# Gate logits in four column groups, and down weights issued ahead of up weights, in a two-layer gated attention and mixture-of-experts kernel

### What is the reference?

```python
x = x + tanh(g_xattn[0]) * _L0_xattn_ref(_layernorm(x), ctx, ...)      # x: (8, 256, 512)
x = x + tanh(g_ffn[0])   * _L0_ffn_ref(_layernorm(x), gate_weight, gate_up_proj, down_proj, similarity)
x = x + tanh(g_xattn[1]) * _L1_xattn_ref(_layernorm(x), ctx, mask)
x = x + tanh(g_ffn[1])   * _L1_ffn_ref(_layernorm(x), gate_w, w1, b1, w2, b2, shared_w1, ...)

def _moe_forward(...):                    # _L0_ffn: 32 experts, 8 chosen, d_ff 192
    router_logits = x @ gate_weight.T     # (2048, 512) @ (512, 32)
    top 8 of softmax; the last 4 may be rerouted to one of the first 4 by similarity
    for each expert: y += (silu(g) * u) @ wd.T * combine    # g, u = split(x @ wgu.T)

def _L1_ffn_ref(...):                     # 8 experts, 2 chosen, hidden 256, and a shared expert
    logits = xf @ gate_w                  # (2048, 512) @ (512, 8)
    routed  = sum of the 2 chosen gates * (gelu(xf @ w1 + b1) @ w2 + b2)
    shared  = gelu(xf @ shared_w1 + shared_b1) @ shared_w2 + shared_b2
```

### What does the change do?

The four chunks of the gate matmul go to four column groups of the array, each with its own 32 partitions of one PSUM bank (`tile_position=(0, c * 32)`), instead of accumulating. ScalarE copies all 128 partitions. The transposition back becomes a float32 matmul against a matrix `fold` with `fold[c * 32 + e, e] = 1`, which adds the four chunks while it turns them. The second gate is padded with zeros to 32 columns. GpSimd builds `fold` and the zeros at the start, and SyncE's loads behind the gates wait for that. Apart from this, in both mixtures the reload of an expert's down weights is issued ahead of the reload of the next expert's up weights.

```diff
-        gate1_sb = sb("gate1_sb", [P, KC, E1])
+        gate1_sb = sb("gate1_sb", [P, KC, E0])
+        fold = sb("fold", [P, E0])
...
-        lgT = [t[0:E0].rearrange("p c q -> p (c q)") for t in (XE, hT)]
+        lgT = [t[:].rearrange("p c q -> p (c q)") for t in (XE, hT)]
...
-            sp.dma_start(gate1_sb[:], gate1).then_inc(routing_in, 16)
-            sp.wait_ge(const_ok, 4)
+            sp.wait_ge(const_ok, 8)
+            sp.dma_start(gate1_sb[:, :, 0:E1], gate1).then_inc(routing_in, 16)
...
+                        next_down(e, b, done(e), at(i, 32 * parts, (16 * b + 32) * parts))
                         next_up(e + 1, slot, done(e + 1), at(i, 32, 16 * b + 48))
-                        next_down(e, b, done(e), at(i, 32 * parts, (16 * b + 32) * parts))
                 e = n_experts - 4
+                next_down(e, 0, done(e), 16 * parts * (e + 2))
                 next_up(e + 1, 1, done(e + 1), 16 * (e + 3))
-                next_down(e, 0, done(e), 16 * parts * (e + 2))
...
+            pool.memset(gate1_sb[:], 0.0).then_inc(const_ok, 1)
+            pool.memset(fold[:], 0.0).then_inc(const_ok, 1)
+            for c in range(KC):
+                pool.wait_ge(const_ok, 9 + c)
+                pool.affine_select(out=fold[:], in_=fold[:], compare_op=ALU.not_equal, fill=1.0, base=-c * E0,
+                                   pattern=[[-1, E0]], channel_multiplier=1).then_inc(const_ok, 1)
...
-                    act.activation(lgT[q % 2][0:E, :], bank[6][0:E, :], ACT.Copy).then_inc(logitsT_ok, 1)
+                    act.activation(lgT[q % 2], bank[6][:], ACT.Copy).then_inc(logitsT_ok, 1)
...
                     for c in range(KC):
-                        mm = pe.matmul(bank[6][0:E, :], gate[:, c, :], xt_of(q)[:, c, :],
-                                       start=(c == 0), stop=(c == KC - 1))
+                        mm = pe.matmul(bank[6][c * E0:(c + 1) * E0, :], gate[:, c, :], xt_of(q)[:, c, :],
+                                       start=True, stop=True, tile_position=(0, c * E0))
...
                     for j in range(4):
-                        mm = pe.transpose(bank[LG_BANKS[m][q % 2]][:, j * E:(j + 1) * E],
-                                          lgT[q % 2][0:E, j * P:(j + 1) * P], ident[0:E, 0:E])
+                        mm = pe.matmul(bank[LG_BANKS[m][q % 2]][:, j * E:(j + 1) * E],
+                                       lgT[q % 2][:, j * P:(j + 1) * P], fold[:, 0:E], start=True, stop=True)
```

More of the change, by code:

```diff
@@ L967, in _ @@
             pe.wait_ge(routing_in, 32)
-            pe.wait_ge(const_ok, 17)
+            pe.wait_ge(const_ok, 23)
             pe.wait_ge(dve_attn1, 6 * NB + 6)
@@ L1396, in differences0 @@
                 dve.tensor_tensor(e8[:], v8[:], top.to_broadcast([P, T, TOPK]), ALU.subtract).then_inc(exp_in, 1)
-            dve.wait_ge(const_ok, 16)
+            dve.wait_ge(const_ok, 22)
             best_experts(0, E0, TOPK, hot, differences0)
```

### What does the profiler show before the change?

One profiled execution on the slowest core, in us unless ns is written; L12 is line 12 of the kernel. 1 busy time (PEld: TensorE's weight loads), 2 busy tenths in 40 slices (PEclk: granted clock), 3 DMA queues, 4 the chain that ended last, 5 costly groups with the idle time before them and its releaser, 6 DMA issues.

```text
span 1176.9 us, 16746 instructions
## 1 busy us (share of the span) xinstructions
PE 1038.7 (88%) x3776; PEld 571.2 (49%) x3777; DVE 504.1 (43%) x1322; ACT 312.4 (27%) x678; POOL 410.8 (35%) x320
## 2 busy tenths in 40 slices
PE   6999999771397999999999999759989999989995
PEld 3555555340144555555555545346634444656663
DVE  5444443779861333333333333246651230444443
ACT  3322222240142222222222222143333212222221
POOL 1000120100002454655554655454170114465553
PEclk9999999895557999999999999979999999999999
DMA  9010101220003677788796877562232123476673
GB/s 298 36 36 36 36 36 53 86 76 1 9 0 89 157 196 176 175 219 208 175 219 155 205 173 189 116 242 107 89 129 86 39 108 130 97 181 142 135 162 51
DMA packets 65084, 142.76 MB, mean 121 GB/s; under 512 B 15895, under 2 KB 16023, under 8 KB 64544
## 3 DMA queue, kind: packets, MB, share of 16 engines
q1 hardware_dynamic: 38512, 90.36, 23.0%
q0 software_dynamic: 25984, 51.56, 22.7%
q10 hardware_dynamic: 560, 0.53, 0.1%
HBM read 105.63 MB, written 47.51 MB: 130 GB/s over the span
## 4 chain that ended last, share of the span: by engine, by line
PE 71%; DMA 11%; DVE 8%; issue 4%; ACT 2%; SPq 1%; DVEq 1%; POOLq 1%; POOL 1%; ACTq 0%
PE bank L1075 16%; PE bank L875 5%; PE bank L840 5%; PE bank L1206 5%; PE bank L1196 5%; PE bank L859 5%; PE bank L1035 5%; DMA wbuf<-w_down 4%; PE bank L903 4%; PE bank L1026 4%; PE bank L1008 3%; PE bank L1040 3%; PE bank L1149 3%; PE bank L1167 3%; PE bank L848 2%
## 5 line engine op out<-in xcount | busy, mean ns | idle before, releaser
L1075 PE MATMUL bank<-wbuf,XE 128*128 x640 | 223.8, 493 | 1.1 <-ACT XE L715 1.0
L1075 PEld LDWEIGHTS bank<-wbuf,XE 128*128 128x128 f32 x640 | 116.2, 192 | 67.5 <-issue 4.1
L1585 DVE TENSOR_TENSOR hm<-bank,sg 128x192 f32<-128x192 f32 x80 | 28.6, 358 | 160.4 <-ACT sg L754 160.4
L524 POOL DMA_INDIRECT x_d<-Y,si x40 | 64.1, 1603 | 90.7 <-issue 33.7
L1035 PE MATMUL bank<-wbuf,hT 128*128 x160 | 83.3, 603 | 6.2 <-DMA wbuf<-w_down 5.5
L524 POOL DMA_INDIRECT x_d<-XL,si x40 | 64.0, 1601 | 65.4 <-DMA x_d<-Y,si 20.9
L754 ACT ACTIVATE sg<-bank 128x192 f32<-128x192 f32 x80 | 26.5, 331 | 226.8 <-PE bank L1075 226.4
L715 ACT ACTIVATE XE<-bank 128x512 f32<-128x512 f32 x116 | 68.7, 592 | 20.4 <-PE bank L903 13.0
L1075 PE MATMUL bank<-cbuf,XE 128*128 x288 | 69.1, 383 | 2.8 <-ACT XE L715 2.8
L479 POOL TENSOR_TENSOR X<-X,vbg 128x512 f32 x16 | 16.7, 1062 | 151.7 <-DVE XL L1253 142.7
L1026 PE MATMUL bank<-cbuf,hT 128*128 x144 | 68.1, 595 | 1.6 <-issue 1.6
(11 more groups left out here) (243 smaller groups left out, 1680.5 us busy)
## 6 DMA issues: line engine op xcount, KB each, us to landing
wbuf<-w_up SPq DMA_DIRECT2D x32, 768.0 KB, 6.1
cbuf<-w SPq DMA_DIRECT2D x16, 512.0 KB, 5.0
wbuf<-w_down SPq DMA_DIRECT2D x32, 192.0 KB
wbuf<-w_down SPq DMA_DIRECT2D x32, 128.0 KB
x_d<-X SPq DMA_DIRECT2D x8, 512.0 KB, 2.8
rows_d<-XL SPq DMA_DIRECT2D x4, 1024.0 KB, 6.0
cbuf<-ctx_t SPq DMA_DIRECT2D x8, 512.0 KB, 4.0
cbuf<-ctx SPq DMA_DIRECT2D x8, 512.0 KB, 3.5
```

The lines of the kernel that those rows point to most:

```text
L524: pool.indirect_dma_start(out=dest, out_offset=bass.IndirectOffsetOnAxis(ap=si[b][:, 0:1], axis=0), in_=Y[b][:], in_offset=None, bounds_ch ...
L1075: mm = pe.matmul(bank[1][:, 0:width], XE[:, c, :], place(wu, e, c), start=(c == 0), stop=(c == KC - 1))
```

### What were the times without the change?

| | before |
|---|---|
| time, median of 3 | 1186.99 us |
| time of the profiled execution | 1178.64 us |
| its span | 1176.9 us |
| TensorE matmuls busy | 1038.7 us, 88% |
| TensorE weight loads busy | 571.2 us |
| VectorE busy | 504.1 us, 43% |
| ScalarE busy | 312.4 us, 27% |
| GpSimd busy | 410.8 us, 35% |
| chain that ended last | PE 71%, DMA 11%, DVE 8%, issue 4% |
| granted TensorE clock, mean | 0.94 |

### What was expected?

TensorE was taken as the engine the rest waits for, except in the first routing, where it and VectorE take turns. Savings of 6.8 + 1 + 3 = 10.8 us from 1186.99 gave 1176 us, range 1169 to 1184.

### Did it help?

Change in run time: -1.7%.

The changed kernel takes 1167.01 us (median of 4 runs, 1165.48 to 1168.99) where the kernel before took 1186.74 us beside it (4 runs, 1185.32 to 1188.95): a ratio of 0.9833, 95% interval 0.9812 to 0.9854, faster by 19.8 us. A later comparison of the same two kernels gave 0.9864 (0.9836 to 0.9892), 16.2 us. The profiled execution of the changed kernel took 1166.9 us, a typical one; that of the kernel before took 1178.64 us, 6.7 us less than any of the four timed beside the changed kernel. So the two first traces lie only 11.7 us apart, and the first trace of before shows less of the loss than the timed runs had.

The account below looks back on a forecast made before the run.

Parts of the forecast that it names:

- the order of the weight loads: Both expert loops: down weights loaded ahead of up weights shorten TensorE's waits for down weights; taken as 3 us.
- some of the 5.5 us: Expert loop, L1035: the part of TensorE's 5.5 us of waits for down weights that the new order takes away.
- new waits on up weights: Expert loop: up weights, now behind the down weights, may bring part of the gain back as waits; 3 us left.
- the column groups in both routings: Gate matmuls of both routings in four column groups: 6.8 us saved in the second, about 1 us in the first.
- The second routing: Gate matmuls 1.4 us for 3.53, turning back 0.4 us dearer: 1.7 us per quarter, 6.8 us for the stage.
- The first routing: Only quarter 0 gains, where VectorE idled 2.14 us; quarters 1 to 3 run beside VectorE; net about 1 us.
- The strongest way to the other side: Column groups run one behind another, turning back costs 3.2 us, late up weights cancel the order's gain: 1190 us; slower 0.06.

### Why was the prediction too high?

**The main cause.** Most of the gain comes from the order of the weight loads, and I had given it 3 us. With only that order changed, the kernel ran at 0.9919 of the kernel before (0.9893 to 0.9944), 9.6 us less, and its first expert loop took 385.4 us where two profiles of the kernel before took 394.3 and 396.6 us. The direction and the mechanism of this step were right: down weights came late because 768 KB of up weights went ahead of them. With the old order and those up loads cut to 192 KB, the loop took 383.1 us, and TensorE waited for one of the 30 reloads of down weights, where it waited for ten and five of them in two profiles of the kernel before. The size was the mistake: 3 us for what measured 9.6. The prediction took "some of the 5.5 us" that the list of waits shows for L1035 as the most there was, and took off a part for new waits on up weights. Two things were wrong in that:

- The row of a wait undercounts. A tile without delay has 0.44 us from its first transposition to the first down matmul. Over the loop this step took 7.2 us more than that in the first profile, where the row says 5.5 us (5.8 us in the second, where it says 4.5). The down matmuls themselves took longer too, 1.12 us for the two passes of L1035 instead of 1.02 where they had waited: over the loop, the steps from there to the next matmuls stood 2.2 us above their usual time, against 0.5 us after the change. In these profiles the waits for gathered rows were shorter as well: the step from the up matmuls to the next tile's transpositions had 1.8 and 5.9 us above its 2.59 us in the two profiles of before, and 0.3 and 0.5 us in the two of after (with the order alone one such wait of 1.5 us was left). All steps of the loop together stood 13.7 and 16.8 us above their undisturbed times before, 3.3 and 4.5 us after. Why the gathers wait less wasn't tried by itself. The measure to forecast by would have been the loop's tiles: an undisturbed pair takes 9.42 us (389.69 to 399.11 in the timeline of before), and each pair that took longer was showing its price.

```profile
389.69 0.44 PE L1046 MATMUL bank<-ident,hm 128*128 128x128 f32 x2
...
399.11 0.44 PE L1046 MATMUL bank<-ident,hm 128*128 128x128 f32 x2
```

- The price on the up side was 0.5 us, one wait in the whole loop (1.3 us with the order changed alone). I had let it take away nearly half.

The Trainium skill, "DMA: Bandwidth & Descriptors", section "Two DMAs through the same engine are not ordered", says that descriptors within one queue of one engine start in order, though they are pipelined. The runs agree with it: of the 30 reloads of down weights behind 768 KB each, TensorE waited for 10, 5 and 4 in three profiles, and behind 192 KB each for one.

**How the terms add up.** The forecast was 10.8 us: 3 for the order, 7.8 for the column groups in both routings. Measured each by itself, the order gave 9.6 us (6.6 to 12.7) and the column groups 3.8 us (0.7 to 7.0), so one term was far too small and the other too large. Together they are 13.4 us; the whole change gave 19.8 and 16.2 us in two comparisons. By stages, with the mean of two profiles of each kernel, the first expert loop went from 395.5 to 384.3 us (11.2 less), the second routing from 57.7 to 51.5 (6.3 less), the first routing from 135.0 to 134.5, while the rest of the shared expert rose from 86.7 to 88.9 us and the second loop from 159.8 to 161.1. These five together are 14.4 us less. What the first comparison had above this is not explained.

**The second routing.** The forecast of 6.8 us took four column groups at 1.4 us for 3.53 us, and 0.4 us more per quarter for turning back by matmul. The gate matmuls took 0.99 us, better than assumed. Turning back took 0.89 us for some 0.4, as assumed, but in quarters 1 and 2 the path grew by only 0.13 us, since TensorE had been idle for 0.35 us there. So at the full clock 2.5 us were to be had in each of quarters 0 to 2 and 1.8 us in quarter 3, where the turn back is bare: 9.3 us. The stage from its first gate matmul to the shared expert's down matmuls shrank from 53.13 to 45.99 us, 7.1 us. The 2.1 us between are a low clock in quarter 0: its gate matmuls took 1.86 us and the shared expert's passes behind them 15.12 us instead of 13.84. The clock was low there before the first short logits began, in three of four profiles with column groups, and in a part of that quarter once without them; its cause stays open. The 7.1 us and the forecast's 6.8 us agree only because these misses cancelled: that is luck.

Behind the stage a part of the gain was lost again. The engine ran its next matmuls at 1.2 GHz for a while: 32 passes of 14.00 us took 15.40, 16.95 and 17.03 us in three profiles. That took back 1.4 to 3.0 us. In one profile with the last quarter's logits left in one column group they took 14.00 us again, and the kernel's time was the same within its interval. So 4.1 to 5.7 us were left of the stage's 7.1, and the forecast had put the clock at nothing. With the columns alone the kernel gained 3.8 us (ratio 0.9968, 0.9941 to 0.9994).

The Trainium skill, "TensorEngine Tiling (Array Packing)", section "Theoretical Speedup", gives up to 4x for a small dimension of 32 or less. The trace agrees: 3.53 us became 0.99 us, 3.6 times less, in float32.

**The first routing.** The forecast was about 1 us, since only quarter 0 is waited for and quarters 1 to 3 run beside VectorE. That was so for quarter 0: VectorE had its first logits 1.9 us sooner, but then idled 7.0 us for those of quarter 1 (5.0 us in the first profile of before). From the stage's first transposition to the experts' choice (L1437) it took 70.4 us in all four profiles with column groups, and 70.0, 71.7, 71.7 and 71.7 us in the four without. Against the first profile of before, the one that the forecast was read from, this is a loss of 0.4 us; against the other three a gain of 1.3 us. The difference is the clock again: the first profile of before kept 2.4 GHz through quarter 1, and the other three did not (the eight passes of its gate matmuls took 3.6 us in the one, 5.3 us in the three). The four profiles with column groups did not either: 16 transposition records behind those matmuls took 3.6 us from start to start where the first profile of before has 2.4 us.

**The strongest way to the other side** was column groups that run one behind another, with waits on up weights as long as those taken away, at 1190 us. Neither happened: the four took 0.99 us together, and 0.5 us of waits came.

**The kernel before itself.** Its profile was an execution of 1178.6 us, and its timed ones beside the changed kernel had 1185 to 1189 us; 24 later ones spread from 1175.8 to 1189.4 us. I took the profile's waits as those of the median. A second profile at 1186.5 us had 1.6 us more in the first routing, 2.4 us more in the first loop and 3.1 us more in the second, with 9.2 us of waits for gathered rows instead of 4.3 us.

### What carries over to other kernels?

Where two loads share a queue and one of them is wanted sooner, put it in front, and look at how many bytes stand ahead of the late one. Read the price of waits from the loop, its tiles against an undisturbed tile, and not from the one row that names the cause; and when the profiled execution is far from the timed ones, widen the range to the side of the timed ones. Behind a dense stretch of TensorE that was shortened, the next matmuls ran at 1.2 GHz for a while here and took back 1.4 to 3.0 us where the last shortened piece had given 1.8 us, so count a gain only with the stretch behind it.

### What did the runs show of the hardware that was not expected?

- Four float32 matmuls of 128 x 32 by 512 columns in four column groups held TensorE for 0.99 us, just over the 0.87 us that one full-width matmul of this length holds it (16 of them took 13.84 us from the first start to the start of what follows).
- TensorE's clock fell to 1.2 GHz right behind a stretch in which it was busy for 6.67 of 8.00 us, but with transpositions and matmuls of 8 columns: granted clock 0.95 there and 0.50 in the 6 us that followed. In the kernel that kept one 3.6 us run of 512-column matmuls in that stretch the granted clock behind it was 1.00 (one profile).
- The three down loads of one expert, 384 KB, came 10.2 us after they were issued (685.50 to 695.66, when TensorE could start on them) when 768 KB of up weights had gone into the same queue 1.3 us earlier. The same loads behind the same 768 KB were there within 7.9 and 7.6 us in two other executions, so the delay varies from one execution to the next.
